# A Mamba-2 mixer with a ternary FFN: the last tile's first FFN blocks taken in parts of their columns

## The diff under test

In the last tile, blocks 0 and 1 are computed in three column ranges (0 to 256, 256 to 384, 384 to 512) and blocks 2 and 3 in two (0 to 384, 384 to 512). A part waits only for the chunks of `x1T` that it reads. The first parts of blocks 0 and 1 stand ahead of the last out-projection, the middle ones and the first parts of blocks 2 and 3 behind the turn of the last chunk, and the last parts in the old place of `up`. A block keeps its banks over its parts; blocks 2 and 3 get banks of `psM`, and the last out-projection of the last tile gets one of `psM` where it had one of `psF`. The other engines' steps are as they were.

```diff
--- before.py
+++ after.py
@@ -274,6 +274,12 @@
         def ffn_first(t):
             return ([("up", t, n) for n in range(EH)] + [("up_end", t, 0)] + [("down", t, 0, c) for c in range(NC)]
                     + [("up", t, EH + n) for n in range(EH)] + [("up_end", t, 1)])
+
+
+        PARTS = [(0, 2 * P), (2 * P, 3 * P), (3 * P, T)], [(0, 3 * P), (3 * P, T)]
+
+        def columns(t, e):
+            return [(0, T)] if t < NT - 1 or e >= 4 else PARTS[e // 2]
 
         def mixer(t):
             return [("mix", t, n) for n in range(MIX)]
@@ -343,9 +349,13 @@
                 if ahead and c == NC - 2:
                     plan.append(("u_split", t + 1))
                 spare(filler)
+            if not ahead:
+                plan += [("up_part", t, 0, 0), ("up_part", t, 1, 0)]
             plan.append(("project", t, NC - 1))
             spare(early, 2)
             plan += [("x1_norm", t, NC - 1), ("turn_x1", t, NC - 1)]
+            if not ahead:
+                plan += [("up_part", t, 0, 1), ("up_part", t, 1, 1), ("up_part", t, 2, 0), ("up_part", t, 3, 0)]
             return plan + filler
 
         def masks(t):
@@ -379,7 +389,7 @@
 
 
 
-        LENGTH = dict(xp=2.6, tr=0.5, dt_first=0.9, cs=0.9, dec=0.2, up=3.45, down=3.45, ffn_last=3.45, gate=2.6, cb=0.2, decay=1.75,
+        LENGTH = dict(xp=2.6, tr=0.5, dt_first=0.9, cs=0.9, dec=0.2, up=3.45, up_part=1.75, down=3.45, ffn_last=3.45, gate=2.6, cb=0.2, decay=1.75,
                       y_state=1.75, new_state=1.75, y_chunk=1.75, project=5.2)
         LAG = {
             "ALL": dict(cb=4.5, decay=-1.1, down=0.5, dt_first=-0.6, dt_second=1.4, ffn_last=1.1,
@@ -409,7 +419,7 @@
             "SP": dict(ffn_store=1.2, ffw0_abs=-20.0, load_uT=0.7, outw=2.7, res=1.9, turn_y=3.6),
         }
         WARM = {'wsum': 1, 'tr': 9, 'y_state': 0, 'new_state': 0, 'y_chunk': 0, 'turn_y': 0, 'turn_x1': 3}
-        START, LATER = ("ffw", "inw", "outw"), ("up", "up_end", "down", "ffn_last", "ffn_store")
+        START, LATER = ("ffw", "inw", "outw"), ("up", "up_part", "up_end", "down", "ffn_last", "ffn_store")
         due, clock = [], 0.0
         for step in PLAN:
             for part in parts(*step[1:]) if step[0] == "mix" else [step]:
@@ -516,10 +526,11 @@
             elif what == "y_chunk":
                 hold(psM, "yc", k, a[2])
             elif what == "project":
-                hold(psF if last else psM, "po", k)
-            elif what == "up":
-                hold(psF, "up", *a)
-                hold(psF, "gt", *a)
+                hold(psF if last and a[0] + 1 < NT else psM, "po", k)
+            elif what == "up" and len(columns(*a)) == 1 or what == "up_part" and a[2] == 0:
+                ring = psM if len(columns(*a[:2])) == 2 else psF
+                hold(ring, "up", *a[:2])
+                hold(ring, "gt", *a[:2])
             elif what == "down":
                 hold(psF, "dn", *a)
             elif what == "ffn_last":
@@ -699,16 +710,22 @@
                                start=(x == 0 and yi == wi), stop=(x == XT - 1 and yi == 1))
                 i.then_inc(sem["po_full"], 1)
 
-            def up(t, e):
+            def up_part(t, e, j):
+
+                a, b = columns(t, e)[j]
                 pe.wait_ge(sem["ffn_ready"], 1)
-                pe.wait_ge(sem["x1T_in"], 16 * NC * (t + 1))
+                pe.wait_ge(sem["x1T_in"], 16 * (NC * t + b // P))
                 for kind, Wm, full in (("up", Wup, "up_full"), ("gt", Wgate, "gate_full")):
-                    bank = take(kind, t, e)
+                    bank = bank_of[kind, t, e] if j else take(kind, t, e)
                     for kd in range(KD):
                         for i in range(2):
-                            ins = mm(bank[:, :], Wm[:, kd, e * P:(e + 1) * P], x1T[:, i, kd, :],
+                            ins = mm(bank[:, a:b], Wm[:, kd, e * P:(e + 1) * P], x1T[:, i, kd, a:b],
                                      start=(kd == 0 and i == 0), stop=(kd == KD - 1 and i == 1))
-                    ins.then_inc(sem[full], 1)
+                    if b == T:
+                        ins.then_inc(sem[full], 1)
+
+            def up(t, e):
+                up_part(t, e, len(columns(t, e)) - 1)
 
             def down(t, h, c):
                 bank = take("dn", t, h, c)
@@ -724,7 +741,7 @@
 
             does = dict(setup=setup, inw=inw, outw=outw, ffw=ffw, u_scale=u_scale, xp=xp, tr=tr, dt_first=dt_first,
                         cs=cs_, dec=dec_, cb=cb_, gate=gate, decay=decay, y_state=y_state, new_state=new_state, y_chunk=y_chunk,
-                        project=project_out, up=up, down=down, ffn_last=ffn_last)
+                        project=project_out, up_part=up_part, up=up, down=down, ffn_last=ffn_last)
             for what, *at_ in order("PE", does):
                 does[what](*at_)
```

## The program it belongs to

```python
x = layernorm(u + mamba2(u))                  # in-projection, conv of 4 taps, scan in chunks, gate, RMS norm, out-projection
up, gate = x @ tern(W_up).T, x @ tern(W_gate).T    # 512 -> 2048 each, weights -s, 0 or +s
out = layernorm(x + (silu(up) * gate) @ tern(W_down).T)
```

## Where the time went without the edit

| what | value |
|---|---|
| time, median of 3 runs | 1701.46 us (1698.78 to 1705.42) |
| the profiled execution, and its span | 1700.41 us, 1699.2 us |
| TensorE, VectorE, ScalarE, GpSimd busy | 93%, 70%, 41%, 23% |
| mean granted TensorE clock | 0.971 |
| granted clock at 1560 to 1580, 1580 to 1600, 1600 to 1620, 1620 to 1640 us | 1.00, 0.91, 0.74, 1.00 |
| TensorE busy in the same four stretches of 20 us | 20.00, 15.52, 13.63, 20.00 us |
| turn of x1's chunk 1, chunk 2 of the last tile: the DMA's start | 1582.58, 1593.19 us |
| the same, from issue to landing | 3.0 us |
| L1076 and L1082, mean of one in 1575 to 1615 us | 686 and 687 ns |

### Profiler output for the unedited kernel

The page is one execution under the profiler, slowest core; times in us unless marked ns, Lnnn a source line. Parts: engine busy times, 40 slices in busy tenths (PEclk is TensorE's granted clock), DMA queues, the critical chain, the costliest instruction groups (busy, mean ns, idle before and its releaser), DMA issues.

```text
span 1699.2 us, 21494 instructions
## 1 busy us (share of the span) xinstructions
PE 1573.6 (93%) x7994; PEld 814.3 (48%) x7994; DVE 1185.9 (70%) x2019; ACT 703.3 (41%) x1095; POOL 392.9 (23%) x415
## 2 busy tenths in 40 slices
PE   4947789999999999999999999999999999999798
PEld 2724435455444554445444554445544554445343
DVE  5766747687867787586875778676875778666444
ACT  5685534334533345234533345333543245332222
POOL 1013400045001530045100540035200450035200
PEclk9968799999999999999999999999999999999899
DMA  7134120012200221012200221002200120002200
GB/s 262 50 113 130 31 50 1 14 33 56 51 14 7 51 50 32 14 25 56 57 2 13 50 51 38 14 19 57 60 4 14 44 55 15 14 8 62 44 1 25
DMA packets 126983, 71.59 MB, mean 42 GB/s; under 512 B 108960, under 2 KB 109472, under 8 KB 125856
## 3 DMA queue, kind: packets, MB, share of 16 engines
q1 hardware_dynamic: 126880, 70.23, 15.9%
HBM read 36.26 MB, written 8.39 MB: 26 GB/s over the span
## 4 chain that ended last, share of the span: by engine, by line
PE 73%; DVE 13%; ACT 4%; issue 4%; DMA 1%; POOL 0%; DVEq 0%; ACTq 0%; POOLq 0%; SPq 0%
PE psF L709 23%; PE psM L553 15%; PE psF L718 10%; PE psM L698 7%; PE psM L687 6%; PE psF L698 3%; PE psM L677 2%; PE psM L666 2%; PE psM L606 1%; DVE work L1076 1%; PE psF L655 1%; ACT hid L1313 1%; DVE work L1082 1%; DVE work L930 1%; DVE work L1044 1%
## 5 line engine op out<-in xcount | busy, mean ns | idle before, releaser
L709 PE MATMUL psF<-x1T,Wup 128*128 128x512 f16 x1024 | 243.7, 381 | 14.3 <-DMA x1T<-x 8.5
L709 PE MATMUL psF<-x1T,Wgate 128*128 128x512 f16 x1024 | 243.2, 381 | 0.0
L718 PE MATMUL psF<-Wdown,hid 128*128 128x512 fp8e4 x1024 | 229.9, 379 | 1.5 <-DVE hid L1086 1.5
L553 PE MATMUL psM<-uTs,Win 128*128 128x512 f16 x960 | 219.8, 384 | 12.4 <-DVE Win L821 7.3
L553 PE MATMUL psM<-Win,uTs 128*128 128x512 f16 (+1 forms) x1152 | 193.5, 316 | 10.4 <-ACT xtok L1238 10.4
L1386 POOL TENSOR_TENSOR work<-xtok,dts 128x1024 f32<-128x1024 f32 x28 | 53.3, 1903 | 631.2 <-ACT xtok L1238 631.2
L1086 DVE TENSOR_TENSOR hid<-work,hid 128x512 f16<-128x512 f32 x128 | 98.1, 766 | 140.6 <-ACT hid L1313 140.6
L930 DVE SCALAR_TENSOR_TENSOR work<-work,cw 128x512 f32<-128x512 f32 x240 | 179.8, 749 | 5.7
L1322 ACT ACTIVATE work<-psF,wsc 128x512 f32<-128x512 f32 x128 | 88.0, 687 | 199.7 <-PE psF L709 199.6
L709 PEld LDWEIGHTS psF<-x1T,Wup 128*128 128x128 fp8e4 x1024 | 99.9, 98 | 127.7 <-DMA x1T<-x 9.0
L709 PEld LDWEIGHTS psF<-x1T,Wgate 128*128 128x128 fp8e4 x1024 | 100.7, 98 | 122.0 <-issue 2.2
(11 more groups left out here) (193 smaller groups left out, 2250.1 us busy)
## 6 DMA issues: line engine op xcount, KB each, us to landing
uTf<-in_uT SPq DMA_DIRECT2D x8, 1024.0 KB, 5.6
res<-in_u SPq DMA_DIRECT2D x32, 256.0 KB, 3.2
out_y<-x SPq DMA_DIRECT2D x32, 256.0 KB, 2.0
hid<-in_W_inT SPq DMA_DIRECT2D x4, 512.0 KB, 8.3
work<-in_W_inT SPq DMA_DIRECT2D x1, 2048.0 KB, 9.4
hid<-in_W_upT SPq DMA_DIRECT2D x2, 1024.0 KB, 7.1
hid<-in_W_gateT SPq DMA_DIRECT2D x2, 1024.0 KB, 5.4
hid<-in_W_downT SPq DMA_DIRECT2D x2, 1024.0 KB, 5.3
```

The source lines that it names most:

```text
L553: i = mm(bank, w if channels_out else x, x if channels_out else w, start=(kd == 0 and wi == ui), stop=(kd == KD - 1 and wi == 1))
L709: ins = mm(bank[:, :], Wm[:, kd, e * P:(e + 1) * P], x1T[:, i, kd, :], start=(kd == 0 and i == 0), stop=(kd == KD - 1 and i == 1))
L718: ins = mm(bank[:, :], hid[:, i, n, c * P:(c + 1) * P], Wdown[:, h * EH + n, :], start=(n == 0 and i == 0), stop=(n == EH - 1 and i == 1))
```

## A guess before measuring

TensorE was taken as the bound when it has data, idling 2.38 and 8.48 us; filling both holes gains 14 us at block 3, VectorE leaves 9 to 10, less a little for the clock: 1692.0 us, range 1687.5 to 1697.0.

## Measured

Run time went down by 0.68%.

The changed kernel takes 1690.77 us (median of 9 runs, 1688.53 to 1697.18). Nine runs of the kernel before give 1705.26 us (1698.78 to 1706.3). The ratio is 0.9932, interval 0.9914 to 0.995, about 11.6 us less. It is that of the means, 1692.6 and 1704.2 us; the two medians are 14.5 us apart, for a reason given next. The profiled execution of the changed kernel took 1696.25 us, its span is 1695.0 us.

What follows compares the result with a forecast made beforehand.

Steps and rivals of the forecast that it cites:

- The projection was to keep the full clock and end slightly earlier: Last out-projection: starts 1.1 us later, takes 5.2 us at full clock instead of 7.04, ends at 1597.1 instead of 1597.9.
- A part of 128 columns was to take about 54 ns a matmul: Last tile's FFN parts: narrow matmuls are cheap, about 54 ns for 128 columns, from 26 ns measured at 16 columns.
- The way to a slower kernel: FFN parts: each part matmul costs a full one's 0.213 us, end 4.5 us late at 1706 us; slower by over 0.5%: 0.05.
- Block 3 was to be done 14 us earlier, with only 9 to 10 us of it kept: Last tile's FFN: TensorE through block 3 at 1609.0, not 1623.1; VectorE's 2.9 us a block leaves 9 to 10 us.
- A little was to be lost to the clock after the new pauses: Last tile, behind new TensorE pauses: the clock takes a little off the 9 to 10 us gain; no size given.

## Review

### Why the prediction was right

**The main cause.** Before, TensorE stood still for 2.38 us ahead of the last tile's last out-projection and for 8.48 us behind it, and came back at half clock both times. The change filled these pauses with FFN columns whose data was there. From the start of the last tile's out-projection of chunk 2 to the end, the kernel takes 109.97 us where it took 119.52, a gain of 9.55 us. The two traces give these terms. Pauses: 11.04 us before (2.38 + 8.48 + 0.18 at the first down product), 4.16 us after (0.32 + 1.00 + 2.66 ahead of block 6 + 0.18), so 6.88 us. Half clock: 1.70 us in the projection and 2.96 us in block 0 before, 1.58 us in block 6 after, so 3.08 us. Against it stand about 0.24 us because narrow matmuls take a little more time per column (twelve groups of eight at 128 columns take 0.448 us each, a quarter of a whole group's 1.727 us is 0.432; the wider parts add 0.05). The sum is 9.72 us, 0.17 us more than measured. With idle matmuls in both pauses and no work moved, the same stretch took 114.90 us: keeping the clock up is worth 4.62 us alone, of which the changed kernel gave 1.58 us back at block 6.

**The projection was to keep the full clock and end slightly earlier: held.** It takes 5.34 us instead of 7.04. It starts 0.96 us later in the stage and the last chunk of x1 lands 0.74 us earlier; 1.1 and 0.8 us had been forecast.

**A part of 128 columns was to take about 54 ns a matmul: held.** Eight of them take 0.45 us, 56 ns each, every one with its own weight load. The forecast had read 26 ns from matmuls of 16 columns; that showed that a matmul has no fixed cost near a whole one's, and the 54 ns are little more than a quarter of the 213 ns taken for 512 columns (216 ns in these traces, 1.727 us for eight). The page "TensorE: Matmul & The Clock Gate" of the Trainium skill gives 55.6 ns for 128 columns (section "Wait — 56ns, not 53.3ns?"), and this trace agrees; its section "Back-to-back issue gap" gives about 81 ns for streams of weight load and matmul, and there the measurement differs. The way to a slower kernel, each part as dear as a whole matmul, thus never opened.

**Block 3 was to be done 14 us earlier, with only 9 to 10 us of it kept: held.** Block 4 begins 13.93 us earlier in the stage. VectorE's tail takes 2.78 us a block (2.9 forecast), block 6 waited 2.66 us for a bank (3 forecast), and the last two matmuls of the first down product came 9.53 us earlier. That VectorE's tail sets this cap is shown by two runs. With the wait for ScalarE's copy taken out of the tail (2.05 us a block) the stretch fell to 105.19 us and all 14 us were kept. With more banks for blocks 6 and 7 it stayed at 110.07 us: the wait moved to the down product (0.89 + 2.17 us), the place was reached 1.35 us earlier, and half clock behind the new pause took 1.49 us. A third run shows how little TensorE's lead was worth: with blocks 2 and 3 taken whole and idle matmuls in their place, the stretch took 111.05 us, 1.08 us more, though 5.2 us of work had left the pause.

**A little was to be lost to the clock after the new pauses: the mechanism held, its size had been left open.** The first matmuls of block 6 lost 1.58 us to half clock. That the clock falls behind such a pause is not certain, as the last section shows, so both this loss and the 1.70 us won back in the projection belong to the two traces and need not recur in every execution.

**The time.** 1692.0 us was forecast and 1690.77 us measured. The forecast's difference to the median then known, 9.4 us, is the 9.55 us of the last stage. That the times themselves lie 1.2 us apart is in part luck: each kernel's times fall into two groups, and 1690.77 us is the highest of the five in the lower group; a median from the other four would have been 1696.0 us, near the end of the range (1697.0). The ratio of the means says 11.6 us. The 2 us that this has beyond the stage's gain go with the groups, of which the kernel before had two of nine runs in the lower one and the changed kernel five; the traces show such differences ahead of the change (3.7 us in the first 300 us), but that chance alone divided the runs so is not shown.

### What to carry to other kernels

A consumer that waits for all columns of its operand can often begin on those that have landed; narrow matmuls cost nearly in proportion to their columns here. What such a filling gains is not the moved work but, at most, the smaller of two things: TensorE's lead, and what the engine behind it can digest. Here the lead was 13.93 us and 9.55 us were kept. The per-block time of that engine is in the timeline, and multiplying it by the blocks between the pause and the next join estimates the cap before anything is built. A wait for a bank may only be the place where the slow engine shows: more banks then move the wait to the next join, and a pause there can cost the clock just as well (of the 1.35 us that they gained here nothing was left).

### What the runs showed of the hardware

Pauses of 2.38, 2.66 and, in the run with more banks, 2.17 us were each followed by TensorE at 1.2 GHz (512 columns every 0.43 us). (Between the last of them and a pause of 0.89 us ahead of it lay only two matmuls.) Pauses of 1.00 us and less alone were not. Yet the length of the pause does not decide it. Each kernel has the same pause of 2.21 or 2.22 us once in each of six earlier tiles, ahead of the same instructions. In the seven traces the clock fell behind 26 of these 42 pauses and stayed at the upper level, 2.4 GHz, behind 16. Two of the kernel before, in the columns of TensorE's timeline:

```profile
555.79 0.39 PE L655 MATMUL psF<-heads_to,cs_from 128*128 128x512 f16 x1 [2.22 <-DVE x L1102]
556.02 2.75 PE L553 MATMUL psM<-Win,uTs 128*128 128x512 f16 x12
...
751.61 0.39 PE L655 MATMUL psF<-heads_to,cs_from 128*128 128x512 f16 x1 [2.21 <-DVE x L1102]
751.83 4.44 PE L553 MATMUL psM<-Win,uTs 128*128 128x512 f16 x12
```

The twelve matmuls take 2.75 us behind the one and 4.44 us behind the other; the granted clock of the 20 us from 555 and from 751 us was 1.00 and 0.91. A fall thus costs 1.7 us here, and whether it comes is not to be read from the pause.

Nor is the stretch at 1.2 GHz set by the pause ahead of it: behind two pauses of the same 8.48 us the slow groups lasted 6.4 us in the kernel before and 3.36 us in the kernel that had only the parts ahead of the projection. The Trainium skill, in "TensorE: Matmul & The Clock Gate", section "What's actually happening", says that the number of matmuls at the lower clock varies from run to run of the same kernel. With one trace of each kernel no run here shows that; the two traces just named are of different kernels, and in both about 15 matmuls were slow, of 512 columns in the one and of 256 in the other.

So an expectation that rests on the clock behind a pause can be wrong by 1.3 to 1.7 us for each pause. Two of the five expectations here missed in this way: one took the slow stretch as 6.4 us where it was 3.36 (1.7 us off), the other did not reckon with a fall behind the pause that it had itself forecast (1.4 us off).
